# Residue contraction by column tiles on the diagonal, a written-out pattern layer, and a first product of 64-row tiles

## The diff under test

- `residues`: of the 128 x 128 pairs only the four diagonal blocks of 32 x 32 are formed. A matmul of `second` has 128 rows, 32 columns of weights and 64 moving columns, and the four blocks go to four column tiles; there are 64 of them per channel in place of 16 with 128 columns of weights and 256 moving columns. VectorE weights them in two instructions of 512 elements per channel where there were eight, and now sums them too; GpSimd has no work left. Sampling is shared by VectorE and ScalarE, samples and second products have two buffers, rows four.
- `evaluate_residues`: cosines and sines lie below each other in 64 rows, so one matmul of 64 x 32 sums both; 64 per channel for 96, all with 256 moving columns.
- `pattern_layer`: TensorE's loop is written out with constant waits, and SyncE's too; loads go in pieces of two rows and alternate with the stores.

```diff
-                        a.mul(g2[:, i, 0, :], imag, -1.0)
-                        a.copy(g2[:, i, 1, :], real)
-                        a.copy(g2[:, i, 2, :], imag).then_inc(kept, 1)
+                        real, imag = (z.rearrange("p i (g m) -> p i g m", g=GROUP) for z in (real, imag))
+                        a.mul(g2[:, i, :, 0, :], imag, -1.0)
+                        a.copy(g2[:, i, :, 1, :], real)
+                        a.copy(g2[:, i, :, 2, :], imag).then_inc(kept, 1)
...
-        rows = net.sb(local, "rows", [P, 2, IMAGES, COLS])
-        xs = net.sb(local, "xs", [P, IMAGES, SUB])
+        rows = net.sb(local, "rows", [P, DEEP, IMAGES, COLS])
+        xs = net.sb(local, "xs", [P, 2, IMAGES, SUB])
         t_sb = net.sb(local, "t_sb", [P, 2, IMAGES, 2, KP])
         res = net.sb(local, "res", [P, CH, 2, MODES])
-        prod = net.sb(local, "prod", [P, 4, 2, 2, 2, KP])
-        acc = net.sb(local, "acc", [P, 4, 2, 2, 2, KP])
-        mask = net.sb(local, "mask", [P, KP])
...
+        rows = net.sb(local, "rows", [P, DEEP, IMAGES, COLS])
+        xs = net.sb(local, "xs", [P, 2, IMAGES, SUB])
         t_sb = net.sb(local, "t_sb", [P, 2, IMAGES, 2, KP])
         res = net.sb(local, "res", [P, CH, 2, MODES])
-        prod = net.sb(local, "prod", [P, 4, 2, 2, 2, KP])
-        acc = net.sb(local, "acc", [P, 4, 2, 2, 2, KP])
-        mask = net.sb(local, "mask", [P, KP])
-        t_ps = net.ps(local, "t_ps", [P, 2, 2, 2, KP])
-        o_ps = net.ps(local, "o_ps", [P, 4, 2, 2, KP])
-        consts, t_ready, t_kept, o_ready, weighted, added, sampled = (net.sem(local, k) for k in (
-            "consts", "t_ready", "t_kept", "o_ready", "weighted", "added", "sampled"))
-        cleared = net.sem(local, "cleared")
-        loaded = [net.sem(local, f"loaded{j}") for j in range(2)]
+        prod = net.sb(local, "prod", [P, 2, 2, IMAGES * 2 * BLOCK])
+        acc = net.sb(local, "acc", [P, 2, IMAGES, 2, BLOCK])
+        block_coef = net.sb(local, "block_coef", [P, IMAGES, 2, BLOCK])
+        mask = net.sb(local, "mask", [P, BLOCK])
+        t_ps = net.ps(local, "t_ps", [P, 4, 2, 2, KP])
+        o_ps = net.ps(local, "o_ps", [P, 2, IMAGES, 2, BLOCK])
...
             def sample(t, j):
-                dve.wait_ge(loaded[j], 128 * t + 128)
-                wait_past(dve, t_ready, 4 * (2 * t + j))
-                for b in range(IMAGES):
-                    col = b * CH + 2 * t + j
-                    last = v.tensor_scalar(xs[:, b, :], rows[:, j, b, :].rearrange("p (x z) -> p x z", z=2)[:, :, 0],
-                                           scale_table[:, bass.ds(col, 1)], bias_table[:, bass.ds(col, 1)], ALU.mult, ALU.add)
-                last.then_inc(sampled, 1)
-
-            def weight(t, j, pairs):
-                i = 2 * t + j
-                for b in pairs:
-                    dve.wait_ge(o_ready, 4 * i + b + 1)
-                    wait_past(dve, added, 4 * (i - 1) + b + 1)
-                    for z in range(2):
-                        last = v.tensor_tensor(prod[:, b, z].rearrange("p c z (k q) -> p (c z) k q", q=MODES),
-                                               o_ps[:, b].rearrange("p c z (k q) -> p (c z) k q", q=MODES),
-                                               res[:, i, z, :].unsqueeze(1).unsqueeze(1).to_broadcast([P, 4, CH, MODES]),
-                                               ALU.mult)
-                    last.then_inc(weighted, 1)
+                i = DEEP * t + j
+                dve.wait_ge(loaded[j][0], 16 * OWN * (t + 1))
+                wait_past(dve, t_ready, 4 * (i - 1))
+                for b in range(OWN):
+                    last = v.tensor_scalar(xs[:, j % 2, b, :], rows[:, j, b, :].rearrange("p (x z) -> p x z", z=2)[:, :, 0],
+                                           scale_table[:, column(t, j, b)], bias_table[:, column(t, j, b)], ALU.mult, ALU.add)
+                last.then_inc(sampled_v, 1)
+
+            def weight(t, j):
+                i = DEEP * t + j
+                dve.wait_ge(o_ready, i + 1)
+                for z in range(2):
+                    last = v.tensor_tensor(prod[:, j % 2, z].rearrange("p (n q) -> p n q", q=MODES),
+                                           o_ps[:, j % 2].rearrange("p b z (k q) -> p (b z k) q", q=MODES),
+                                           res[:, i, z, :].unsqueeze(1).to_broadcast([P, BANK // MODES, MODES]), ALU.mult)
+                last.then_inc(weighted, 1)
+                v.drain()
+                flat = acc[:].rearrange("p c b z n -> p (c b z n)")
+                v.tensor_tensor(flat, flat, prod[:, j % 2].rearrange("p c n -> p (c n)"), ALU.add)
...
-            pipeline(dve, PAIRS, [(2, lambda t: weight(t, 1, (0, 1))), (1, lambda t: sample(t, 1)), (2, lambda t: weight(t, 1, (2, 3))),
-                                  (1, lambda t: weight(t, 0, (0, 1))), (0, lambda t: sample(t, 0)), (1, lambda t: weight(t, 0, (2, 3)))])
...
+            pipeline(dve, ROUNDS, staged((2, sample), (0, weight)))
...
+            a = nc.scalar
+
+            def sample(t, j):
+                i = DEEP * t + j
+                act.wait_ge(loaded[j][1], 16 * OWN * (t + 1))
+                wait_past(act, t_ready, 4 * (i - 1))
+                for b in range(OWN, IMAGES):
+                    last = a.activation(xs[:, j % 2, b, :], rows[:, j, b, :].rearrange("p (x z) -> p x z", z=2)[:, :, 0],
+                                        ACT.Identity, scale=scale_table[:, column(t, j, b)], bias=bias_table[:, column(t, j, b)])
+                last.then_inc(sampled_a, 1)
+
+            def keep(t, j):
+                i = DEEP * t + j
+                wait_past(act, o_ready, i - 1)
+                for b in range(4):
+                    act.wait_ge(t_ready, 4 * i + b + 1)
+                    a.copy(t_sb[:, j % 2, 2 * b:2 * b + 2], t_ps[:, b]).then_inc(t_kept, 1)
+            pipeline(act, ROUNDS, staged((1, keep), (2, sample)))
...
             def first(t, j):
-                i = 2 * t + j
-                pe.wait_ge(sampled, i + 1)
+                i = DEEP * t + j
+                pe.wait_ge(sampled_v, i + 1)
+                pe.wait_ge(sampled_a, i + 1)
                 for b in range(4):
-                    wait_past(pe, t_kept, 4 * i + b - 1)
+                    wait_past(pe, t_kept, 4 * (i - 1) + b + 1)
                     for k in range(2):
-                        last = m.matmul(t_ps[:, b % 2, k].rearrange("p z n -> p (z n)"), xs[:, 2 * b + k, :],
+                        last = m.matmul(t_ps[:, b, k].rearrange("p z n -> p (z n)"), xs[:, j % 2, 2 * b + k, :],
                                         g1[:, i].rearrange("p z n -> p (z n)"), start=True, stop=True)
                     last.then_inc(t_ready, 1)
             def second(t, j):
-                i = 2 * t + j
-                for b in range(4):
-                    pe.wait_ge(t_kept, 4 * i + b + 1)
-                    wait_past(pe, weighted, 4 * (i - 1) + b + 1)
-                    for k in range(2):
-                        dst = o_ps[:, b, k].rearrange("p z n -> p (z n)")
-                        m.matmul(dst, t_sb[:, j, 2 * b + k, 0, :], g2[:, i, 1:3].rearrange("p z n -> p (z n)"),
-                                 start=True, stop=False)
-                        last = m.matmul(dst, t_sb[:, j, 2 * b + k, 1, :], g2[:, i, 0:2].rearrange("p z n -> p (z n)"),
-                                        start=False, stop=True)
-                    last.then_inc(o_ready, 1)
-
-            pipeline(pe, PAIRS, [(0, lambda t: first(t, 0)), (1, lambda t: second(t, 1)),
-                                 (0, lambda t: first(t, 1)), (0, lambda t: second(t, 0))])
+                i = DEEP * t + j
+                wait_past(pe, weighted, i - 1)
+                pe.wait_ge(t_kept, 4 * i + 4)
+                for b in range(IMAGES):
+                    for z in range(2):
+                        for g in range(GROUP):
+                            last = m.matmul(o_ps[QUAD * g:QUAD * g + QUAD, j % 2, b].rearrange("p z n -> p (z n)"),
+                                            t_sb[:, j % 2, b, z, QUAD * g:QUAD * g + QUAD],
+                                            g2[:, i, g, 1 - z:3 - z].rearrange("p z n -> p (z n)"),
+                                            start=(z == 0), stop=(z == 1), tile_position=(0, QUAD * g))
+                last.then_inc(o_ready, 1)
+            first(0, 0)
+            for i in range(CH):
+                if i + 1 < CH:
+                    first((i + 1) // DEEP, (i + 1) % DEEP)
+                second(i // DEEP, i % DEEP)
...
-        e1_all = net.sb(local, "e1_all", [P, 2, GROUP, BANK])
-        by_image = net.sb(local, "by_image", [P, 3, SETS, GROUP, BLOCK])
+        e1_all = net.sb(local, "e1_all", [P, 2, GROUP, COLS])
+        by_image = net.sb(local, "by_image", [P, 2, IMAGES // 2, GROUP, BLOCK])
...
...
         def loads_done(r, parity):
-            return 24 * (r - parity) + 48
+            return 48 * (r - parity) + 96
         @block.sync
```

(171 more changed lines are left out.)

20 lines of the change are left out of this document (8 added, 12 removed).

## What the kernel has to compute

```python
# layer 1
xs = x[:, :, ::2, ::2]                                     # 128 x 128 points
alpha = jnp.fft.fft2(xs)
inv1 = 1.0 / (wp1[None, :, :, :] - lam1[:, None, None, None])
inv2 = 1.0 / (wp2[None, :, :, :] - lam2[:, None, None, None])
t1 = jnp.einsum('biox,oikp->bikpx', alpha, inv1)
res1 = jnp.einsum('bikpx,xikq,ikpq->bkpq', t1, inv2, res)  # k: 32 channels out, p and q: 4 modes
e1 = jnp.exp(wp1[:, :, :, None] * zy[None, None, None, :])
e2 = jnp.exp(wp2[:, :, :, None] * zx[None, None, None, :])
tmp = jnp.einsum('abpq,bipz->abqiz', res1, e1)             # evaluation's first product
x1 = jnp.real(jnp.einsum('abqiz,biqx->aizx', tmp, e2))
...
# layer 3
neighbors = jnp.stack([xp[:, :, i:i + h, j:j + w] for i, j in offsets], axis=2)
binary_codes = jax.nn.sigmoid(10.0 * (neighbors - center))
lbp = jnp.einsum('bcnhw,n->bchw', binary_codes, power_weights) / 255
```

## Where the time went without the edit

| what | value |
|---|---|
| median of 3 runs | 11536.18 us (11534.84 to 11543.32) |
| profiled execution, its own time | 11557.16 us |
| its span in the trace | 11555.4 us |
| TensorE busy / VectorE / ScalarE / GpSimd | 80% / 81% / 72% / 3% |
| mean granted TensorE clock | 0.93 of full |

### Its profile

How to read it: one execution, slowest core, us unless ns; L and a number is a source line. 1 busy time by engine, 2 the same in 40 slices (tenths; PEclk the granted TensorE clock), 3 DMA queues, 4 the chain that set the end, 5 groups by cost and what they waited for, 6 DMA issues and landing times. The chain is left out here.

```text
span 11555.4 us, 371019 instructions
## 1 busy us (share of the span) xinstructions
PE 9195.5 (80%) x157346; PEld 4633.0 (40%) x157346; DVE 9388.5 (81%) x10940; ACT 8357.7 (72%) x5451; POOL 298.0 (3%) x132
## 2 busy tenths in 40 slices
PE   0988789976657699688888888888888888888788
PEld 0333333334435577333333333333333333333454
DVE  6777656657776588699999999999999999998787
ACT  0555455546531144499999999999999999999688
POOL 0000000000004500000000000000000000000000
PEclk9999999998878899799999999999999999999899
DMA  7999799986642188555555555555555555554566
GB/s 282 252 257 256 210 248 261 265 221 258 270 175 67 52 277 271 123 106 109 104 103 105 108 103 102 109 105 102 104 110 103 104 105 107 104 103 90 160 199 177
DMA packets 1191273, 1840.17 MB, mean 159 GB/s; under 512 B 129953, under 2 KB 934945, under 8 KB 1119649
## 3 DMA queue, kind: packets, MB, share of 16 engines
q1 hardware_dynamic: 1189920, 1819.70, 62.6%
HBM read 734.71 MB, written 411.04 MB: 99 GB/s over the span
## 5 line engine op out<-in xcount | busy, mean ns | idle before, releaser
L1947 DVE SCALAR_TENSOR_TENSOR grown_ex<-ratio,ex 128x2048 f32<-128x2048 f32 x1024 | 2330.8, 2286 | 241.7 <-PE out L2080 127.1
L2080 PE MATMUL out<-ex,kan_basis 32*32 32x512 f32 x32768 | 1485.9, 642 | 574.0 <-DVE z L1929 304.8
L1825 ACT ACTIVATE ex<-ex 128x2048 f32<-128x2048 f32 x1024 | 1925.6, 1898 | 4.1
L2080 PE MATMUL out<-grown_ex,kan_basis 32*32 32x512 f32 x32768 | 1599.5, 643 | 52.2 <-DVE grown_ex L1947 51.3
L556 PE MATMUL conv<-uc,w 128*32 128x512 f32 x12288 | 1447.6, 597 | 16.4 <-DMA uc<-u 16.3
L1821 ACT ACTIVATE ex<-kin,offset 128x2048 f32<-128x2048 f32 x512 | 1017.3, 1994 | 67.0 <-PE out L2080 53.8
L463 ACT ACTIVATE v<-conv,cb 128x512 f32<-128x512 f32 x512 | 351.3, 686 | 922.1 <-PE conv L556 540.4
L2080 PEld LDWEIGHTS out<-ex,kan_basis 32*32 32x32 f32 x32768 | 399.0, 105 | 1090.4 <-issue 1023.5
L2080 PEld LDWEIGHTS out<-grown_ex,kan_basis 32*32 32x32 f32 x32768 | 545.2, 106 | 639.4 <-issue 544.8
L556 PEld LDWEIGHTS conv<-uc,w 128*32 128x32 f32 x12288 | 462.9, 109 | 754.9 <-issue 645.1
L2199 DVE TENSOR_TENSOR d<-xt 128x2313 f32<-128x2313 f32 (+2 forms) x256 | 621.8, 2494 | 149.3 <-PE acc L2256 149.0
(11 more groups left out here) (282 smaller groups left out, 16948.7 us busy)
## 6 DMA issues: line engine op xcount, KB each, us to landing
uc<-u SPq DMA_DIRECT2D x2048, 129.0 KB, 3.2
xt<-in_x SPq DMA_DIRECT2D x128, 1024.0 KB, 7.1
t<-v SPq DMA_DIRECT2D x128, 1024.0 KB, 8.7
back_k<-ku SPq DMA_DIRECT2D x1024, 128.0 KB, 5.1
xt<-in_x SPq DMA_DIRECT2D x32, 2048.0 KB, 7.7
xt<-t SPq DMA_DIRECT2D x64, 1024.0 KB, 6.5
tt<-t SPq DMA_DIRECT2D x64, 1024.0 KB, 10.5
x<-x SPq DMA_DIRECT2D x64, 1024.0 KB, 4.9
```

Of the source, the lines that this page charges most:

```text
L1825: a.activation(ex[:, j], ex[:, j], ACT.Exp, scale=-1.0).then_inc(exps, 1)
L1947: v.scalar_tensor_tensor(grown_ex[:, j % 2], ratio[:], LARGEST, ex[:, j], ALU.min, ALU.mult).then_inc(grown, 1)
L2080: last = m.matmul(out[rows(i), g, :], k["kan_basis"][rows(g), kind - 1, n, :], base[rows(g), cols(i)], start=(n == 0), stop=(n == BASES - ...
```

## On the chip

Run time went down by 2.9%.

The changed kernel takes 11203.49 us in the median of four runs (11198.62 to 11212.96), the kernel before 11539.75 us beside it: a ratio of 0.9708 (95% interval 0.9692 to 0.9725), 336 us less. The two profiled executions differ by 354.0 us (spans 11555.4 and 11201.4 us).

| stage, from and to | before, us | after, us | difference |
|---|---|---|---|
| residues: first sample to first move of the coefficients | 493.8 | 221.1 | -272.7 |
| evaluation: from there to the last addition | 684.4 | 625.8 | -58.6 |
| window layer, not touched: first to last product on VectorE | 5896.0 | 5949.0 | +53.0 |
| pattern layer: first matmul to last copy out of PSUM | 787.0 | 711.9 | -75.1 |

The account below looks back on a forecast made before the run. The prediction took TensorE to bound all three changed stages. Savings of about 155 us in residues, 45 in evaluation and 40 in the pattern layer, 240 in all, gave 11295 us, from 11200 to 11390.

Parts of the forecast that it names:

- a channel of residues takes 9.2 to 9.8 us: Residue stage: 14.3 us a channel falls to 9.2 to 9.8, with narrow second products and second buffers; 32 channels save about 155 us.
- The 84.3 us of waiting: Residue stage: TensorE's wait for the samples, 84.3 us in all, read as most of its time not busy.
- The feared case: Residues: narrow column tiles run one after another, 35.7 us a channel, ending near 12350 us; slower had chance 0.04.
- evaluation's first product, 128 records at 27 to 36 ns, some 45 us: Evaluation: 128 records for 192 cost 3.5 to 4.6 us a channel instead of 5.8, saving some 45 us in all.
- DMA is the next limit: Evaluation: DMA, at a share of 0.86 and moving only half a megabyte less per channel, limits next after TensorE.
- writing out TensorE's loop gives some 40 us: Pattern layer: loop turns and register waits cause half of TensorE's 73.9 us unexplained idle time; writing out returns some 40 us.

## Afterwards

### Why the prediction was right, and its terms too small

The forecast was 11295 us, from 11200 to 11390, for a kernel that then took 11203 us, 336 us less than before: the direction and the main mechanism held, the sizes of most terms did not. The forecast added 155, 45 and 40 us, 240 in all. In the two profiled executions the change is 354 us: 273 from the residue contraction, 59 from the evaluation, 75 from the pattern layer, less 53 that a layer lost which the change does not touch. That the time lies within the range, 3 us from its lower end, is luck: with that loss nearly undone by 59 drains on VectorE the kernel took 11159.45 us, below the range.

**The main cause is the residue contraction, 493.8 us before and 221.1 us after, and it takes both halves of the change.** With full products but samples taken ahead of the weighting in two buffers, the stage took 398.2 us, 96 less than before. With the narrow products but samples taken after the weighting in one buffer it took 422.8 us, 71 less. Together they give 273, more than the sum of 167, because each alone runs into what the other removes. With the full products VectorE became the limit, busy 100% of the stretch: it weights eight pieces per channel, and its samples are held up by GpSimd's sums. With the old samples TensorE waited 5.0 us per channel for them. After the change, in a stretch of 100 us, TensorE is busy 85% and no other engine over 62%. What ScalarE's share of the sampling adds was not tried by itself.

**Step "a channel of residues takes 9.2 to 9.8 us", worth 155 us: mechanism right, size wrong.** It took 6.9 us, and two prices were too high. The forecast priced a 128x32 record with 64 moving columns at 36 ns, the price of one with 128 columns; it measured 63.9 us / 4096 = 15.6 ns, so 128 of them take 2.0 us instead of 4.6. With half the columns a record cost less than half, and no fixed cost per record as large as 36 ns was met. And the first product was taken at 324 ns a record from a trace in which TensorE kept waiting for samples at a granted clock of 0.90; with the waits gone and the clock at full it measured 234 ns, 3.75 us a channel instead of 5.2. That the waits did it, and not the narrow products, the kernel with full products and early samples shows: there the same records cost 242 ns. With the waits made longer, at a clock of 0.77, they took 390 ns. The two prices together make 4.0 us a channel, or 130 us. The term was short by 118: after the change TensorE still stands idle 1.2 us a channel, which the sum left out, and the channel before took 15.4 us over the whole stage, not the 14.3 of the stretch that was read. The 84.3 us of waiting that the forecast read belong to one of two rows of the first product; in the whole stage it waited 105.1 us for samples. The feared case, that column tiles run one after another, did not occur: the records last 220 ns each and cost 15.6.

**What the forecast did not see in the residues: GpSimd held up VectorE.** Before, samples took 657 ns in the mean and up to 2386 ns; with GpSimd idle they took 342 and at most 348. With only the sums put back on GpSimd, one of 2363 ns per channel, the mean was 621 and the longest 2418 ns. There 26 of the 128 samples took over 500 ns, and each of them ended 82 to 93 ns after the end of a sum that it met; none of the other 102 ran inside a sum. So a sample that meets a sum waits for its end. The Trainium skill has such a rule in "SBUF — State Buffer", section "SBUF: two separate sides": the port pair that VectorE and GpSimd share is an "exclusive lock", not a bandwidth split, held for a whole instruction, where VectorE's instruction reads two inputs from SBUF or runs in a mode that uses both ports. The trace agrees with a lock, by those ends, 82 to 93 ns behind a sum's; whether a sample is of such a kind, it does not tell. In the changed kernel it costs nothing (225.5 us for the stage with the sums on GpSimd, 221.1 without), since VectorE has room; with full products it filled VectorE: 256 samples took 216 us where 342 ns each would make 88.

**Step "evaluation's first product, 128 records at 27 to 36 ns, some 45 us": right for the product, short for the stage, which gained 59.** The records cost 31.0 ns, 4.0 us a channel. Before, they cost 5.3 us a channel and not the 5.8 of the forecast, which added two rows that overlap: 111.2 and 73.9 us, together 168.5 us of busy time. So the product gave 41.5 us, and TensorE's busy time in the whole stage fell by 42.3 (627.5 to 585.2). The other 16.3 us are idle time, for which the forecast had no term; 14.1 us of it stood ahead of the second product, before, with nothing shown that it waited for, and its cause stays open. No run took this edit by itself. That DMA is the next limit was not met: in stretches of 100 us its share fell from 0.86 to 0.79, and TensorE went from 96% to 99.6% busy.

**Step "writing out TensorE's loop gives some 40 us": right cause, too small, and read from the wrong row.** With the loop put back and all else as changed, the layer took 818.8 us instead of 711.9; with SyncE's loads put back and TensorE written out it took 713.4. So the written-out loop is the whole gain and the smaller loads are none of it; under the loop the layer was 32 us longer with the small loads (818.8 against 787.0 before), where the branch also took 4.5 us instead of 3.5, and which of the two did that was not tried. The forecast credited half of the 73.9 us of unexplained idle time to the loop. That idle time stayed (66.8 us of 650). What went is the idle time at the loop's turns, 2.7 us at each of 14 beside a branch of 3.5 us, 37.4 us in all; the view put much of it down as a wait for ScalarE (23.2 us before, none after). That the half of another row has nearly this size is luck. And what the forecast left out are faster matmuls: for the same 18432 records TensorE was busy 680.1 us before and 638.5 after, at a mean granted clock of 0.94 and 0.99, with 97 us of the layer at 1.2 GHz before and 15 after. These 41.6 us, and 33.5 us less of idle time, are the 75. With the loop put back the busy time is 684.9 us again. So a turn of the loop costs standstill and then slower matmuls.

**What no term held: 53 us lost in the window layer.** Its code is the same, but VectorE has 59 instructions fewer ahead of it, so its loop begins at the 3468th instead of the 3527th instruction. With 59 drains added on VectorE, and nothing else, the layer went back from 5949.0 to 5900.1 us and the kernel to 11159.45 us. In the run with the sums back on GpSimd, an edit outside this layer that left VectorE's loop at the 3454th, the layer took 5809.1 us. The time goes at the loop's 28 turns: there VectorE stood still 4.8 us in the mean before, 5.9 after, 4.8 with the drains and 0.8 in the last run, 134, 164, 134 and 21 us in all. That locates 30 of the 53 us; the rest is not located. The waits that the view leaves unexplained mislead here: 60.0 us before and 116.1 with the drains, for the same layer time, because at most turns before the view names TensorE. The 59 drains, with no other edit, show that the place of the loop is worth 49 us. The 140 us between the last run and the changed kernel, nearly the 155 forecast for the whole residue stage, came with another edit; two more runs with the loop at the 3468th, under other edits, took within 3 us of the changed kernel's layer, so the place is the likely cause, but it was not moved there alone. The Trainium skill has a reason in "Runtime: NRT & Kernel Launch", section "Instruction fetch mechanics": instructions are fetched ahead in blocks in sequence, and a taken branch to a block that is not held stalls the engine. The trace agrees so far as loop turns are where much of the time goes, 0.8 to 5.9 us of standstill at each by the loop's place; which places are good, no run here settles.

### What to carry to other kernels

Price a matmul on narrow tiles from the nearest row with as many tiles side by side, scaled to its columns (36 ns at 128 columns would have made 18 at 64, for 15.6 measured), and take prices from a stretch where the engine isn't waiting: the 324 ns read here were 234 without the waits. Before adding two rows, see whether they overlap in time: the 185.1 us of two rows here were 168.5. Ask of a stage what each engine would take alone: here removing either the wait or the work gave 96 and 71 us, and both together 273. Before crediting a few tens of us to an edit, compare the stages that it does not touch: 59 instructions ahead of a loop, and nothing else, were worth 49 us here.

### What the runs showed of the hardware

The time of one unchanged layer by the place of VectorE's loop among VectorE's instructions, counted in the built program, and the mean standstill of VectorE at a turn, over all the traces of this study:

| loop begins at | layer, us | standstill at a turn, us |
|---|---|---|
| 3454 | 5809.1 | 0.8 |
| 3468 | 5949.0, 5947.3, 5946.2 | 5.9, 6.0, 5.8 |
| 3483 | 5895.9 | 4.9 |
| 3527 | 5896.0, 5900.1 | 4.8, 4.8 |
| 3537 | 5906.8 | 4.8 |

Repeats at the same place agree within 5 us although other engines' code differed, and the places differ by up to 140 us in no order that these five places show. The second surprise is the price of a wait on TensorE: with 5.0 us of waiting per channel the granted clock fell to 0.77, and 16 matmul records that take 3.75 us at full clock took 6.74.
